# A causal convolution on TensorE: contracting over 64 rows, two channels in opposite halves of the array

## The chip, the cores and the metric

The kernel runs on all 8 cores of one Trainium2 chip. Each core works on 16 of the 128 batch rows, and no core talks to another. The metric is the device time in microseconds of the slowest core. Before the change the median of 3 runs was 226.05 us (225.02 to 226.13). In the profiled execution the time was 225.69 us, and the span of its slowest core (core 6), from its first to its last instruction, was 223.9 us, so that 1.8 us lie around the span. All trace times below are counted from the start of that span.

## The reference

The input is x[128 batch rows, 64 channels, 1024 steps]. Four residual layers follow one another:

```python
x = x + conv(x)       # layer 0: masked causal convolution, one 1024-tap kernel per channel, plus a skip term D
x = x + lora1(x)      # layer 1: rank-16 adapter, one of 8 picked by each batch row's index
x = x + lora2(x)      # layer 2: rank-16 adapter, one of 64 picked likewise
x = x + mix(x)        # layer 3: 64x64 channel mixing and bias, one of 32 picked likewise

# layer 0, for a batch row of length n and channel h:
K = 2 * Re( sum_n Cs[h, n] * exp(dtA[h, n] * t) )     # t = 0..1023, 64 complex modes
y = causal_conv(mask * x, K) + mask * x * D ;  y = mask * y
```

The mask is 1 for the steps below the batch row's length. The reference computes the convolution by an FFT; the kernel computes it as products with a Toeplitz table.

## The kernel before

**Stages.** Up to about 41 us the kernel computes the parameters and the first taps. From about 42 to 175 us it convolves, one channel after another, and beside that it makes the later taps and prepares the adapters. From 178 us on it applies the three adapter and mixing layers to 8 pairs of batch rows and stores them. The last stage isn't touched by the change.

**The taps.** The 64 channels stand in four groups, `GROUPS = ((0, 2), (8, 4), (24, 5), (44, 5))`: group g starts at the first number and has four times as many channels as the second (8, 16, 20, 20). For each group a chain runs over the engines: GpSimd makes the angles (`angles`, L341 and L342) and the decay arguments (L336, L337); VectorE reduces the angles to one turn (`turns`, L627 to L638); ScalarE takes sines and exponentials (`trig`, `decay`); GpSimd weighs the sines (`weigh`, L346, L347); VectorE multiplies them into two factors (`tables`, L650 to L656); TensorE multiplies the factors (`kernel_products`, L819 and L823), with outputs in four column strips of 32; ScalarE and VectorE split the result into a high and a low f16 part (`high_k` L454, `low_k` L660); and `store_k` (L280) writes both to `k_rows` in HBM, 4 DMAs a group.

**The tables.** For each channel `load_toeplitz` (L310, SyncE's queue) reads 64 rows of 4352 bytes from `k_rows`. Each row begins one tap after the row before it, so that the 64 partitions hold a Toeplitz table of 64 rows with 1088 columns, with high and low part side by side. Even channels load the lower 64 partitions and odd ones the upper 64. TensorE contracts over 128 rows, so the other 64 partitions need the same table shifted by 64 taps: `copy_rows` (L687, VectorE) copies 1024 columns from the loaded half into the other. There are `TS` = 10 table slots, and the load of channel h waits until channel h - 10 has been convolved.

**The input.** `x_back` is x with its 128 time steps of a block in reverse on the partitions and (block, batch row) as 128 columns a channel. Chunks of 8 channels are loaded (GpSimd's queue, 512 KB each), `high_x` (L432, ScalarE) rounds them to f16 `xh`, and `low_x` (L351, GpSimd) takes the rest `xl`.

**The convolution** of one channel (`convolve`, L841) has 8 block lags d. For each there are three products, table high by `xh`, table high by `xl`, table low by `xh`, with 128 x 128 weights from the table and 128 - 16 d moving columns. That makes 24 matmuls and 1728 moving columns a channel, and 1536 matmuls in all. Four channels fill one PSUM bank; three banks take turns. `keep` (L707, VectorE) merges a bank with x under the mask, `high_x1` (L480, ScalarE) and `low_x1` (L712, VectorE) split the result for the last stage.

**The order of the work** is written out by hand, each engine having its own list. VectorE's loop runs over 16 banks: a copy, `keep(n)`, three more copies, `low_x1(n - 1)`, and between them the adapter and tap jobs. TensorE runs through the channels; `kernel_products(2)` comes after channel 5 and `kernel_products(3)` after channel 13. Between channels stand four each of `turn_b` (L852), `turn_a` (L860) and `join` (L873), which prepare the adapters. ScalarE issues `store_k` from the same list as its splits. TensorE starts the last stage (L909) when all 16 `low_x1` are done.

Of the kernel before, what the change touches and what calls it, by code (L numbers as in the profile page):

```python
# [6 lines left out]
F32 = mybir.dt.float32  # L7
F16 = mybir.dt.float16
# [5 lines left out]
P = 128  # L14
# [3 lines left out]
H = 64  # L18
# [21 lines left out]
TS = 10  # L40
HALF = P // 2
TW = L + HALF
K_AT = (None, None, 1, 3)
K_AFTER = (None, None, 5, 13)
XHS = 3
CONV_BANKS = 3
# [24 lines left out]
def upper(h):  # L71
    return h % 2
# [31 lines left out]
SPLIT_A = (3, 4, 5, 6, 9, 11, 12, 13)  # L104
GATHER_B, GATHER_A = (5, 7), (6, 8)
K_TABLES = (None, None, 0, 2)
IW_AT = 8


def beside(jobs, n):  # L110

    return [k for k, h in enumerate(jobs) if h // BANK_CH == n]
# [6 lines left out]
def storage(nc, ctx):  # L119
# [26 lines left out]
    m.x_back = sb("x_back", [P, XBS, XC, JB], F32)  # L146
    m.xt = sb("xt", [P, XS * XC // BANK_CH, JB, BANK_CH], F32)
    m.xh = sb("xh", [P, XHS, XC, JB], F16)
    m.xl = sb("xl", [P, XHS, XC, JB], F16)
# [43 lines left out]
def program(nc, x, x_back, par, d_skip, consts, ids, b_tab, a_tab, w_tab, out):  # L193
    V, S, PE, GP = nc.vector, nc.scalar, nc.tensor, nc.gpsimd
    with ExitStack() as ctx:
# [21 lines left out]
        table_copied = sem("table_copied")  # L217
# [19 lines left out]
        def conv_bank(n):  # L237
            return ps[:, n % CONV_BANKS, :]

# [42 lines left out]
        def loaded_rows(h):  # L282
            return slice(HALF, P) if upper(h) else slice(0, HALF)

        with nc.Block() as block:
            @block.sync
            def _(sp):
# [5 lines left out]
                sp.dma_start(m.x_back[:, 0, :, :], x_back[:, 0:XC, :]).then_inc(first_x_back_loaded[0], 16)  # L293
                sp.dma_start(m.const[:, NFIRST:NCONST], consts[:, NFIRST:NCONST]).then_inc(rest_loaded, 16)
                for n in range(1, XBS):
                    sp.dma_start(m.x_back[:, n, :, :], x_back[:, n * XC:(n + 1) * XC, :]).then_inc(first_x_back_loaded[n], 16)
# [8 lines left out]
                def load_toeplitz(h):  # L305

                    if h >= TS:
                        sp.wait_ge(conv_done, h - TS + 1)
                    rows = loaded_rows(h)
                    sp.dma_start(m.toep[rows, h % TS, :, :].rearrange("p t s -> p (t s)"),  # L310
                                 bass.AP(m.k_rows.tensor, (h * KPAD + 1) * 2, [[2, HALF], [1, 2 * TW]])
                                 ).then_inc(toep_loaded[h % TS], 16)

                store_k(sp, 0, (0, 1))
                sp.wait_ge(pad_stored, 16)
                for h in range(H):
                    if h < GROUPS[1][0] and h % GROUPS[0][1] == 0:
                        sp.wait_ge(first_k_stored[h // GROUPS[0][1]], 16)
                    for g in range(1, len(GROUPS)):
                        if h == GROUPS[g][0]:  # L320
                            sp.wait_ge(k_stored, 16 * E * g)
                    load_toeplitz(h)
# [672 lines left out]
```

## Time and profile before

| | |
|---|---|
| median of 3 runs | 226.05 us |
| profiled execution, time / span | 225.69 / 223.9 us |
| spans of the 8 cores | 221.1 to 223.9 us |
| busy: PE, DVE, ACT, POOL | 134.8, 169.0, 70.7, 72.1 us |
| mean granted TensorE clock, core 6 | 0.873 of full speed |
| HBM read, written per core | 31.47 MB, 4.49 MB |

PE is TensorE's matmuls and PEld its weight loads, which run beside them; DVE is VectorE, ACT ScalarE, POOL GpSimd, SP SyncE; a q behind a name is the engine's sequencer, which issues DMAs. In the views below L841 is line 841 of the kernel. A view that says "ps<-xh,toep" names what is written and what is read. Matmuls overlap one another, so the distance from one start to the next is what a matmul costs in a stream, not its own duration. The granted clock is given as a share of 2.4 GHz; 0.5 is 1.2 GHz.

### The profile page before, as it was taken

How to read it: one execution, taken by the hardware profiler on the slowest of the kernel's cores; microseconds unless marked ns; L12 is line 12 of the kernel's file. 1: busy time of each engine (PE TensorE's matmuls, PEld its weight loads, DVE VectorE, ACT ScalarE, POOL GpSimd, SP SyncE). 2: the span in 40 equal slices, each digit the busy share in tenths (PEclk: the TensorE clock that was granted, in tenths of full speed). 3: DMA queues.
4: the chain of work that ended last, by engine and by line, in shares of the span. 5: the costliest groups of instructions: out<-in, count | busy, mean ns of one | idle time of the engine just before them, and what ended most of it. 6: DMA issues, size and time to landing. Idle time of an engine off the chain costs nothing.

```text
span 223.9 us, 5425 instructions; the slowest of 8 cores (221.1 to 223.9 us)
## 1 busy us (share of the span) xinstructions
PE 134.8 (60%) x2352; PEld 117.3 (52%) x2352; DVE 169.0 (75%) x275; ACT 70.7 (32%) x106; POOL 72.1 (32%) x65
## 2 busy tenths in 40 slices
PE   0000100631486519948694996857967399999982
PEld 0000000631486519948694996747966386556640
DVE  1899796999939993999499799699899824554441
ACT  2135053006401831254322224213331134334441
POOL 1578794665681096050063053080000000000000
PEclk9999999995558555996999599997999859999998
DMA  4996149725798635999999999997530001222233
GB/s 106 247 341 154 40 163 217 179 32 149 204 259 205 161 100 121 264 236 236 227 191 273 276 188 257 228 235 177 161 95 3 0 3 74 113 97 94 98 136 145
DMA packets 14010, 36.31 MB, mean 162 GB/s; under 512 B 5346, under 2 KB 5538, under 8 KB 13986
## 3 DMA queue, kind: packets, MB, share of 16 engines
q1 hardware_dynamic: 8850, 25.49, 44.6%
q0 software_dynamic: 2992, 10.23, 16.7%
q10 hardware_dynamic: 2144, 0.25, 0.9%
q8 instruction: 18, 0.29, 0.6%
q14 instruction: 6, 0.05, 0.1%
HBM read 31.47 MB, written 4.49 MB: 161 GB/s over the span
## 4 chain that ended last, share of the span: by engine, by line
DVE 51%; PE 30%; issue 8%; ACT 4%; POOL 2%; DMA 1%; ACTq 1%; SPq 0%; DVEq 0%
DVE toep L687 16%; PE ps L841 8%; DVE a_hl L728 5%; PE ps L939 5%; DVE xt L707 4%; PE ps L897 4%; PE ps L860 3%; PE ps L909 3%; DVE x1l L712 3%; DVE k_rounded L627 3%; DVE k_cu L650 2%; PE ps L944 2%; PE ps L925 2%; PE ps L943 2%; DVE work L574 1%
## 5 line engine op out<-in xcount | busy, mean ns | idle before, releaser
L841 PE MATMUL ps<-xh,toep 128*128 128x128 f16 (+7 forms) x1024 | 72.7, 211 | 28.0 <-DVE toep L687 25.2
L841 PEld LDWEIGHTS ps<-xh,toep 128*128 128x128 f16 x1024 | 68.3, 108 | 29.9 <-issue 15.2
L841 PE MATMUL ps<-xl,toep 128*128 128x128 f16 (+7 forms) x512 | 69.5, 211 | 0.1
L687 DVE COPY toep<-toep 64x2048 f16<-64x2048 f16 x64 | 52.5, 820 | 1.9
L841 PEld LDWEIGHTS ps<-xl,toep 128*128 128x128 f16 x512 | 51.8, 108 | 0.2 <-issue 0.2
L819 PE MATMUL ps<-k_v,k_u 128*32 128x32 f32 x128 | 2.6, 243 | 49.2 <-DVE k_v L656 49.2
L819 PEld LDWEIGHTS ps<-k_v,k_u 128*32 128x32 f32 x128 | 2.1, 153 | 49.4 <-issue 26.9
L480 ACT ACTIVATE x1h<-xt 128x512 f16<-128x512 f32 x16 | 10.0, 628 | 42.3 <-DVE xt L707 42.2
L707 DVE COPY_PREDICATED xt<-mask,ps 128x512 f32<-128x512 uint8 x16 | 11.8, 738 | 14.4 <-PE ps L841 14.1
L351 POOL TENSOR_TENSOR xl<-x_back,xh 128x1024 f16<-128x1024 f32 x8 | 17.2, 2145 | 1.2 <-ACT xh L432 1.1
L370 POOL DMA_DIRECT2D xt<-in_x x5 | 3.0, 608 | 42.0 <-DVE x1l L712 42.0
L728 DVE SCALAR_TENSOR_TENSOR a_hl<-work,a_hl 64x1024 f16<-64x1024 f32 x8 | 14.5, 1818 | 0.2
L712 DVE TENSOR_TENSOR x1l<-xt,x1h 128x512 f16<-128x512 f32 x16 | 12.0, 751 | 0.6
L800 DVE TENSOR_TENSOR ql<-ps,qh 64x128 f16<-64x128 f32 x8 | 2.3, 289 | 13.4 <-ACT qh L538 13.4
L786 DVE TENSOR_TENSOR toep<-ps,toep 128x1024 f16<-128x1024 f32 x8 | 9.7, 1215 | 2.6 <-ACT toep L527 2.5
L542 ACT ACTIVATE toep<-ps,wn 128x512 f32<-128x512 f32 x8 | 5.5, 687 | 17.4 <-PE ps L944 17.4
L527 ACT ACTIVATE toep<-ps 128x1024 f16<-128x1024 f32 x8 | 8.2, 1023 | 8.4 <-PE ps L897 8.4
L860 PE MATMUL ps<-const,work 128*128 128x64 f32 x64 | 9.2, 304 | 2.4 <-DVE btl L717 2.4
L432 ACT ACTIVATE xh<-x_back 128x1024 f16<-128x1024 f32 x8 | 8.4, 1046 | 7.2 <-DMA x_back<-in_x_back 6.1
L807 DVE TENSOR_SCALAR toep<-ps,wn 128x512 f32<-128x512 f32 x8 | 6.0, 750 | 5.6 <-PE ps L944 5.6
L860 PEld LDWEIGHTS ps<-const,work 128*128 128x128 f32 x64 | 8.7, 219 | 2.6 <-issue 2.6
L346 POOL TENSOR_TENSOR k_su<-k_su,par 128x640 f32<-128x640 f32 (+1 forms) x3 | 4.3, 1438 | 17.7 <-ACT k_cu L437 17.7
(134 smaller groups left out, 313.6 us busy)
## 6 DMA issues: line engine op xcount, KB each, us to landing
toep<-k_rows SPq DMA_DIRECT2D x64, 272.0 KB, 6.9
out<-toep SPq DMA_DIRECT2D x8, 512.0 KB, 2.7
x_back<-in_x_back POOLq DMA_DIRECT2D x6, 512.0 KB, 9.5
xt<-in_x POOLq DMA_DIRECT2D x5, 512.0 KB, 8.2
xt<-in_x SPq DMA_DIRECT2D x3, 512.0 KB, 9.7
x_back<-in_x_back SPq DMA_DIRECT2D x2, 512.0 KB, 6.8
const<-in_consts SPq DMA_DIRECT2D x1, 288.0 KB
mix<-in_consts SPq DMA_DIRECT2D x1, 256.0 KB
```

Source lines behind the costliest of these rows:

```text
L351: GP.tensor_tensor(m.xl[:, n % XHS, :, :], m.x_back[:, n % XBS, :, :], m.xh[:, n % XHS, :, :], ALU.subtract).then_inc(xl_ready, 1)
L432: S.activation(m.xh[:, n % XHS, :, :], m.x_back[:, n % XBS, :, :], ACT.Copy).then_inc(xh_ready, 1)
L480: S.activation(by_time(m.x1h, n), x_chunk(n), ACT.Copy).then_inc(x1h_ready, 1)
L687: V.tensor_copy(to, of).then_inc(table_copied, 1)
L707: V.copy_predicated(x_chunk(n), m.mask[:].rearrange("p j b h -> p (j b) h"), conv_bank(n).rearrange("p (h t) -> p t h", h=BANK_CH)).then_i ...
L712: V.tensor_tensor(by_time(m.x1l, n), x_chunk(n), by_time(m.x1h, n), ALU.subtract).then_inc(x1l_ready, 1)
L728: V.scalar_tensor_tensor(m.a_hl[others, p, :], m.a_s[rows, p // 2 % 2, :], A_SCALE, m.a_hl[rows, p, :], ALU.mult, ALU.subtract).then_inc(a ...
L786: V.tensor_tensor(m.xnl[:, p % 2, :], turned(p), m.xnh[:, p % 2, :], ALU.subtract).then_inc(xnl_ready, 1)
L841: last = PE.matmul(to[:, d * B:JB], m.toep[:, h % TS, cols, part], xs[:, slot, h % XC, 0:JB - d * B], start=(d == 0 and part == 0 and xs i ...
L860: last = PE.matmul(turned_a[:, j, :, :], m.a_s[:, k % 2, j * P:(j + 1) * P], const(m, "ident_a").rearrange("p (b l r) -> p b l r", b=4, l= ...
L897: last = PE.matmul(turned(p)[:, j * P:(j + 1) * P], xs[:, j, 2 * p:2 * p + 2, :].rearrange("p b h -> p (b h)"), m.ident[:], start=start, s ...
L939: PE.matmul(ps[:, 4 + half, :], w[:, p, :], xs[:, p % 2, cut], start=(i == 0), stop=False)
```

## The change

The convolution contracts over 64 rows instead of 128. Channels go in pairs q: `channels(q)` gives a low channel, whose table lies in partitions 0 to 63, and the channel four above it, whose table lies in partitions 64 to 127 of the same slot. Each of the two has its own table DMA, as before of 64 rows of 4352 bytes. A table of 64 rows with 1088 columns now serves alone: there are 16 lags of 64 steps, each with three products for each of the two channels. `copy_rows` is gone. The input `x_back` is laid out anew on the host, with the same bytes: 64 reversed steps on each half of the partitions, and 256 columns (half block, block, batch row) a channel. The matmuls of the two channels alternate and go to different PSUM banks. There are 8 table slots of two channels, and 4 banks.

```diff
-TS = 10
+TS = 8
+LAGS = L // HALF
-CONV_BANKS = 3
+CONV_BANKS = (0, 1, 2, 7)
+def channels(q):
+    low = q // BANK_CH * XC + q % BANK_CH
+    return low, low + BANK_CH
+SPLIT_A = (1, 1, 2, 2, 4, 4, 5, 6)
+GATHER_B, GATHER_A = (2, 3), (3, 4)
+K_AFTER = (None, None, 3, 7)
...
+                def load_toeplitz(q):
+                    if q >= TS:
+                        sp.wait_ge(conv_done, q - TS + 1)
+                    for side, h in enumerate(channels(q)):
+                        sp.dma_start(m.toep[HALF * side:HALF * (side + 1), q % TS, :, :].rearrange("p t s -> p (t s)"),
+                                     bass.AP(m.k_rows.tensor, (h * KPAD + 1) * 2, [[2, HALF], [1, 2 * TW]])
+                                     ).then_inc(toep_loaded[q % TS], 16)
...
-                def copy_rows(h):
-                    dve.wait_ge(toep_loaded[h % TS], 16 * (h // TS + 1))
-                    low = m.toep[0:HALF, h % TS, HALF:TW, :].rearrange("p t s -> p (t s)")
-                    high = m.toep[HALF:P, h % TS, 0:L, :].rearrange("p t s -> p (t s)")
-                    to, of = (low, high) if upper(h) else (high, low)
-                    V.tensor_copy(to, of).then_inc(table_copied, 1)
...
+                def convolve(q):
+                    group, i = q // BANK_CH, q % BANK_CH
+                    if i == 0:
+                        pe.wait_ge(xl_ready, group + 1)
+                        if group >= 2:
+                            pe.wait_ge(x1_ready, 2 * (group - 1))
+                    pe.wait_ge(toep_loaded[q % TS], 32 * (q // TS + 1))
+                    slot = group % XHS
+                    for d in range(LAGS):
+                        first = d // 2
+                        cols = slice(HALF * d, HALF * d + P)
+                        of = slice((1 - d % 2) * JB, (2 - d % 2) * JB - first * B)
                         for part, xs in ((0, m.xh), (0, m.xl), (1, m.xh)):
+                            for side in range(2):
+                                rows = slice(HALF * side, HALF * (side + 1))
+                                to = conv_bank(2 * group + side)[:, i * JB + first * B:(i + 1) * JB]
+                                last = PE.matmul(to, m.toep[rows, q % TS, cols, part], xs[rows, slot, i, of],
+                                                 start=(d == 0 and part == 0 and xs is m.xh), stop=(d == LAGS - 1 and part == 1))
                     last.then_inc(conv_done, 1)
```

The hand-written orders now run over 8 groups of 8 channels (4 pairs, two banks). VectorE's list becomes:

```python
                low_k(1)
                turns(2)
                make_mask()
                tables(2)
                for n in range(XCHUNKS):
                    for h in of_group(n):
                        for jobs, do in ((TURN_B, low_b), (TURN_A, low_at), (JOIN, keep_mix)):
                            if h in jobs:
                                do(jobs.index(h))
                    keep(2 * n)
                    keep(2 * n + 1)
                    if n < 2:
                        low_k(n + 2)
                    low_x1(2 * n)
                    low_x1(2 * n + 1)
                    if n == 0:
                        turns(3)
                        tables(3)
                    for p in range(PAIRS):
                        if n == SPLIT_A[p]:
                            low_a(p)
                    if n == IW_AT:
                        add_identity()
```

ScalarE's list has the same shape (`high_x(n + 2)`, the adapter splits, `high_k(n + 2)` and `store_k` for n < 2, two `high_x1`, and at n = 0 `decay(3)` and `trig(3)`). GpSimd's list runs over the 8 groups in the same way. On TensorE `kernel_products(2)` comes after pair 3 (channel 7) and `kernel_products(3)` after pair 7 (channel 15); the adapter jobs keep their places by channel number.

## Rows read from the trace of the kernel before

**Rows 1.** Page: busy time by engine, granted clock and DMA share in 40 slices.
```profile
PE 134.8 (60%) x2352; PEld 117.3 (52%) x2352; DVE 169.0 (75%) x275; ACT 70.7 (32%) x106; POOL 72.1 (32%) x65
...
PEclk9999999995558555996999599997999859999998
DMA  4996149725798635999999999997530001222233
```
**Rows 2.** Page: shares of the chain that ended last, by engine and line.
```profile
DVE 51%; PE 30%; issue 8%; ACT 4%; POOL 2%; DMA 1%; ACTq 1%; SPq 0%; DVEq 0%
DVE toep L687 16%; PE ps L841 8%; DVE a_hl L728 5%; PE ps L939 5%; DVE xt L707 4%; PE ps L897 4%; PE ps L860 3%; PE ps L909 3%; DVE x1l L712 3%; DVE k_rounded L627 3%; DVE k_cu L650 2%; PE ps L944 2%; PE ps L925 2%; PE ps L943 2%; DVE work L574 1%
```
**Rows 3.** Windows: length; busy us (count) of PE, PEld, DVE, ACT, POOL; clock, DMA share, GB/s.
```profile
41.00:178.00 137.00, 93.55 (x1896) 90.73 (x1896) 118.51 (x160) 41.31 (x54) 47.76 (x38) 0.82 0.74 179
...
90.00:155.00 65.00, 49.88 (x955) 48.57 (x953) 56.08 (x72) 21.44 (x26) 18.84 (x15) 0.91 0.99 234
```
**Rows 4.** Waits: who waited for whom, us in total, times, longest.
```profile
PE ps L841 <- DVE toep L687: 25.2, 16, 7.4
...
DVE xt L707 <- PE ps L841: 14.1, 6, 3.4
```
**Rows 5.** Page, groups: the table copies and `keep` (busy, mean ns, idle before).
```profile
L687 DVE COPY toep<-toep 64x2048 f16<-64x2048 f16 x64 | 52.5, 820 | 1.9
...
L707 DVE COPY_PREDICATED xt<-mask,ps 128x512 f32<-128x512 uint8 x16 | 11.8, 738 | 14.4 <-PE ps L841 14.1
```
**Rows 6.** Timeline of PE at full clock, one channel: start us, length us, instruction.
```profile
94.95 0.22 PE L841 MATMUL ps<-xl,toep 128*128 128x128 f16 x1
...
95.63 0.18 PE L841 MATMUL ps<-xl,toep 128*128 128x32 f16 x1
...
95.70 0.17 PE L841 MATMUL ps<-xl,toep 128*128 128x16 f16 x1
...
95.81 0.22 PE L841 MATMUL ps<-xl,toep 128*128 128x128 f16 x1
```
**Rows 7.** The chain that ended last, pieces in order: start us, us, what.
```profile
62.60 0.76 PE ps L819 x40
...
84.94 3.07 PE ps L841 x48
...
153.40 1.08 PE ps L873 x24
...
177.78 0.70 DVE x1l L712
178.53 1.46 PE ps L909 x24
```
**Rows 8.** Timeline of PE: the first convolution matmul, one `turn_b`, one `turn_a`.
```profile
41.88 0.28 PE L841 MATMUL ps<-xh,toep 128*128 128x128 f16 x1
...
92.16 2.03 PE L852 MATMUL ps<-const,b_s 128*128 128x128 f32 x16
...
105.48 2.10 PE L860 MATMUL ps<-const,work 128*128 128x64 f32 x16
```
**Rows 9.** Timeline: `turns(2)` on DVE, first and last of six.
```profile
49.10 0.49 DVE L627 TENSOR_SCALAR k_rounded<-k_tu 128x640 f32<-128x640 f32 x1
...
52.68 0.82 DVE L638 SCALAR_TENSOR_TENSOR k_tv<-k_tv 64x640 f32<-64x640 f32 x1
```
**Rows 10.** Timeline of ACT's queue: `store_k(1)`.
```profile
47.13 1.76 ACTq L280 DMA_DIRECT2D k_rows<-khl  x4
```
**Rows 11.** Page: SP's and ACT's DMA queue, and issues (KB each, us to landing).
```profile
q1 hardware_dynamic: 8850, 25.49, 44.6%
...
toep<-k_rows SPq DMA_DIRECT2D x64, 272.0 KB, 6.9
...
x_back<-in_x_back POOLq DMA_DIRECT2D x6, 512.0 KB, 9.5
```
**Rows 12.** Weight loads at one line, ns min/median/max; 64*128 is 64 rows.
```profile
L925 PEld LDWEIGHTS ps<-qf,mix x16: 182/186/265, 184.1 to 217.1; 64*128 64x128 f32 x16
```

More of the change, by code:

```diff
@@ L66, with first_pair @@
 NIDS = B + QUADS + PAIRS
-def upper(h):
-    return h % 2
+def channels(q):
+    low = q // BANK_CH * XC + q % BANK_CH
+    return low, low + BANK_CH
+def first_pair(g):
+    return min(q for q in range(H // 2) if max(channels(q)) >= GROUPS[g][0])
 def shape_constants():
@@ L102, with of_group @@
 TURN_B, TURN_A, JOIN = (19, 31, 39, 46), (26, 34, 42, 51), (32, 41, 48, 56)
[L104 to L112, printed above, removed]
+SPLIT_A = (1, 1, 2, 2, 4, 4, 5, 6)
+GATHER_B, GATHER_A = (2, 3), (3, 4)
+K_AFTER = (None, None, 3, 7)
+IW_AT = 3
+def of_group(n):
+    return range(n * XC, (n + 1) * XC)
 class Core:
@@ L303, in _ @@
                 sp.dma_start(m.k_rows[:, 0:P, :].rearrange("h z s -> h (z s)"), m.zeros[0:H, :]).then_inc(pad_stored, 16)
[L305 to L312, printed above, removed]
+                def load_toeplitz(q):
[5 more added lines that the diff above has]
+                                     ).then_inc(toep_loaded[q % TS], 16)
                 store_k(sp, 0, (0, 1))
                 sp.wait_ge(pad_stored, 16)
-                for h in range(H):
-                    if h < GROUPS[1][0] and h % GROUPS[0][1] == 0:
-                        sp.wait_ge(first_k_stored[h // GROUPS[0][1]], 16)
+                for q in range(H // 2):
+                    for h in channels(q):
+                        if h < GROUPS[1][0] and h % GROUPS[0][1] == 0:
+                            sp.wait_ge(first_k_stored[h // GROUPS[0][1]], 16)
                     for g in range(1, len(GROUPS)):
-                        if h == GROUPS[g][0]:
+                        if q == first_pair(g):
                             sp.wait_ge(k_stored, 16 * E * g)
-                    load_toeplitz(h)
+                    load_toeplitz(q)
                 rows = out.rearrange("b c t -> (b c) t")
@@ L879, in _ @@
                 kernel_products(1)
-                for h in range(H):
-                    convolve(h)
+                for q in range(H // 2):
+                    convolve(q)
                     for g in range(1, len(GROUPS)):
-                        if h == K_AFTER[g]:
+                        if K_AFTER[g] == q:
                             kernel_products(g)
-                    for jobs, do in ((TURN_B, turn_b), (TURN_A, turn_a), (JOIN, join)):
-                        if h in jobs:
-                            do(jobs.index(h))
+                    for h in (2 * q, 2 * q + 1):
+                        for jobs, do in ((TURN_B, turn_b), (TURN_A, turn_a), (JOIN, join)):
+                            if h in jobs:
+                                do(jobs.index(h))
                 def turn_back(p):
```

121 lines of the change are left out of this document (40 added, 81 removed).

## The prediction

> **What bounds the kernel now.** I read the page first. VectorE is busy for 75% of the span and TensorE for 60% [rows 1]. A mean over the span hides stages, so the chain of waits comes next: VectorE holds 51% of the chain that ended last, and the table copies of L687 alone 16%, twice the share of the convolution's own matmuls [rows 2]. The windows show why. In the 137 us of the convolving stage VectorE is busy 118.5 us, TensorE 93.6 [rows 3]. The waits give the direction: TensorE waits 25.2 us for the copies, and VectorE waits 14.1 us for TensorE in `keep` [rows 4]. The 64 copies cost 52.5 us of VectorE's time, 820 ns on average [rows 5]. So this stage goes at the pace of VectorE's list, (175 - 42) / 64 = 2.1 us a channel, where TensorE in a free stretch makes a channel in 95.81 - 94.95 = 0.86 us [rows 6], or 3.07 / 2 = 1.54 us while the clock is at 1.2 GHz [rows 7]. One more limit is near. From 90 to 155 us the DMA engines have a share of 0.99 at 234 GB/s [rows 3].
>
> **What goes.** 52.5 us of copies leave VectorE. What is left there in the stage is 118.5 - 52.5 = 66 us of 137, so VectorE ceases to be the bound; what it still has is less than TensorE's work, counted next. Its two waits on TensorE's path (the banks and the adapter splits) have slack of several pairs, since the four banks give each group of pairs the time of a whole group.
>
> **What TensorE pays.** A pair has 16 lags x 3 products x 2 channels = 96 matmuls, for 48 of two channels before. Each half of the array streams 3456 columns, what two channels streamed before. The trace of before has no f16 matmul over 64 rows, so the price is bounded from its neighbours.
> - In a warm stream the narrow matmuls, with 128 weight columns each, start 26 ns apart: three steps take 95.70 - 95.63 = 0.07 to 0.08 us [rows 6]. The 128-column ones are some 54 ns apart. If the two halves run at the same time, but each matmul with its weight load still takes 26.5 ns of issue, each product of two costs the larger of 53 ns and its streaming time. That is 6 x 56 + 42 x 53 ns = 2.56 us a pair. At 1.2 GHz the streams of 128, 112, 96 and 80 columns count with 107, 93, 80 and 67 ns: 6 x (107 + 93 + 80 + 67 + 4 x 53) ns = 3.35 us.
> - From below: the products for the taps go to four column strips in turn, and 40 of them take 0.76 us, 19 ns each, at the low clock, less than their streaming alone could take one by one [rows 7]. This is the one place of the trace where strips of the array take turns, and there they overlap. Were the same true here, 96 x 19 ns = 1.8 us, or the columns' 2 x 0.86 = 1.72 us.
> - From above: if the halves don't overlap, 96 matmuls cost as four channels, 4 x 0.86 = 3.44 us warm and 4 x 1.54 = 6.2 us cold.
>
> I take 2.56 us, since the narrow matmuls have the same 128 weight columns as those to come, and since the tap products show that parts of the array overlap. That is 1.28 us a channel, half more than before, but under the 2.1 us at which channels go now.
>
> Two rules of the Trainium skill bear on this place. "TensorEngine Tiling (Array Packing)", Performance Considerations, has each matmul pay about 60 cycles whatever its width, and warns not to tile by a dimension that is small already. That speaks against this change, most of whose products are narrow; at 2.4 GHz it would be 25 ns, and by it the pair costs what I took. "TensorE: Matmul & The Clock Gate", Part 3, says that row tiles overlap and that each further tile adds about 4 ns to the span; by it a pair would cost 2 x 0.86 + 48 x 0.004 = 1.9 us, the second rival below. The strips of [rows 7] agree with an overlap; no row here shows it for rows of the array.
>
> **The sum along TensorE.** The first convolution starts at 41.9 us [rows 8]; nothing ahead of it changes but one copy of 0.7 us that TensorE waits for, which goes into the rounding.
> 1. Pairs 0 to 3: one cold at 3.35 us, three at 2.56: 52.9 us.
> 2. `kernel_products(2)`, about 1.0 us with its skip terms (40 in 0.76 us [rows 7]). It needs `tables(2)`. `turns(2)` starts at about 42.7 instead of 49.1 [rows 9]. From there to the products took 62.6 - 49.1 = 13.5 us before, with four copies and a `keep` in between; without them I take 10: ready at 53. So TensorE is not held up: 53.9 us.
> 3. Pairs 4 to 7, 4 x 2.56: 64.1 us. Their taps are stored from 42.7 instead of 47.1 [rows 10], so their tables load from about 46.5; two tables at 234 GB/s take 2.4 us, and pair 4 is there by 51.
> 4. `kernel_products(3)` needs `tables(3)`. VectorE passes `keep`, `keep`, `low_k(2)`, which waits for ScalarE, and two `low_x1`, which wait for ScalarE's four DMA issues in `store_k(2)` (1.8 us [rows 10]). So `turns(3)` starts at 58.7 and the tables are ready 10 to 13.5 us later; I take 69. TensorE stands for 5 us (bounds 1 and 8) where it now goes on: a new wait. With the products: 70.1 us.
> 5. Pairs 8 to 31: one cold, 23 warm: 62.2 us. `turn_b` 2.03, `turn_a` 2.10 [rows 8] and `join` 1.08 [rows 7], four of each: 20.8 us. Together 153.1 us.
> 6. Tables not there in time and stretches at the low clock: 3 us (bounds 0 and 12, see the first rival). 156.1 us.
> 7. Tail: two `keep` and two `low_x1`, 2 x 0.74 [rows 5] + 2 x 0.70 [rows 7] = 2.9 us, where now a bank is half as much work: 159.0 us.
>
> Before, the last stage starts at 178.5 us [rows 7]. It starts 19.5 us earlier and is itself not changed. Against the profiled execution: 225.69 - 19.5 = 206.2 us; that execution lies 0.36 us under the median of the runs, so against the median it would be 206.5. I say 206.
>
> **The DMA side.** The bytes are the same. After 46.5 us there remain 56 tables of 272 KB [rows 11], and 6 + 5 + 4 transfers of 512 KB for `x_back`, `xt` and the adapters: 23.5 MB, at 234 GB/s 100 us: 147 us, and with the last landing and the last pair about 151. TensorE's sum is 2 to 5 us behind this, so the two limits nearly meet. The VectorE copy was also a buffer: a late table now reaches TensorE directly. The rate may be more than 234 GB/s when asked: the tables' queue moved 25.49 MB in 44.6% of the span, 255 GB/s [rows 11].
>
> **The rivals.**
> - *The DMA engines take over as the bound.* For it: the share of 0.99 already at today's pace [rows 3], and tables that already take 6.9 us to land [rows 11]. Against it: eight slots of two tables are 16 tables ahead, where there were 10. With 200 GB/s the bytes take 117 us; last stage at 46.5 + 117 + 3 + 3 = 169.5, time 216 to 217. Chance 0.13.
> - *The second half of the array costs nearly nothing.* For it: 19 ns a matmul in the tap products [rows 7]. Against it: those have 32 weight columns, not 128. TensorE's sum falls by 32 x 0.7 = 22 us, and the DMA side decides at 151 + 2.9 = 154 less a little if the rate rises: last stage at 150 to 154, time 197 to 201, say 200. Chance 0.20.
> - *The halves don't run together, and the kernel gets slower.* Place: `convolve`; price: 3.44 us a pair instead of 2.56. Against it stands the overlap of the strips [rows 7]; for it, that no row shows two row halves at once, and that a weight load over 64 rows in the last stage takes 186 ns [rows 12] and gains nothing by its fewer rows. Sum: 41.9 + 6.2 + 31 x 3.44 + 2.0 + 20.8 + 3 + 2.9 = 183.4 us, the wait for `tables(3)` being covered. That is 4.9 us later than now, time 230.6. The point from which it decides: 71 us beside the pairs, so (178.5 - 71) / 32 = 3.36 us a pair is break-even. Chance 0.19; with it goes a small chance, 0.03, of something worse, such as weight loads that no longer hide behind the matmul before them.
> - *Nothing comes of it:* a pair at about 3.3 us, or waits of 19 us in all. Chance 0.05.
>
> **How the numbers follow.** The forecast, 206 us with 202 to 211 as its own range (a pair of 2.45 to 2.65 us, the waits of steps 4 and 6), has 0.40. The DMA bound 0.13, the cheap second half 0.20, no overlap 0.19, worse 0.03, nothing 0.05. About 0.5% is what a measurement of this kernel can tell from no change. Faster by over 0.5%: 0.40 + 0.13 + 0.20 = 0.73 and 0.01 from the even case, 0.74. Within 0.5%: 0.05. Slower: 0.21. The range reaches down to 196, below the cheap half, and up to 230, which takes in the DMA case and half of the no-overlap case.
>
> **What the profile after would show.** Right: L687 gone; starts of convolution matmuls some 26 ns apart at full clock, and 2.56 us a pair; VectorE busy about 116 us; TensorE's wait for `k_v` near 65 us, 1 to 8 us long; last stage at 159 us. A DMA bound: TensorE waiting for `toep<-k_rows` by 10 us or more, share near 1 from 60 us on. Cheap half: starts under 20 ns apart. No overlap: wide matmuls of the two halves 54 ns apart, and a pair at 3.4 us. The forecast is wrong if a pair isn't within 2.4 to 2.7 us, or if TensorE's waits in the stage come to more than 15 us.

## The result and the profile after

The changed kernel takes 239.66 us (median of 4 runs, 238.38 to 240.46) beside 226.09 us before (225.02 to 227.1): a ratio of 1.0595 [1.0527, 1.0664]. It is 13.6 us slower where 20 us less were forecast. In the profiled execution (240.46 us) core 6 has the longest span, 238.7 us, as it had before with 223.9.

The page of the changed kernel, after: busy time, granted clock, the instruction queue (packets, MB, share), shares of the chain that ended last, the costliest group, and the tables' transfers.
```profile
PE 141.5 (59%) x3888; PEld 122.0 (51%) x3888; DVE 112.5 (47%) x211; ACT 71.7 (30%) x106; POOL 69.0 (29%) x65
...
PEclk9999999987577575589769975899799958999999
...
q8 instruction: 30, 0.49, 0.9%
...
PE 55%; issue 21%; DVE 18%; POOL 2%; DMA 1%; ACT 1%; SPq 0%; DVEq 0%
...
L829 PE MATMUL ps<-xh,toep 64*128 64x128 f16 (+7 forms) x2048 | 74.2, 209 | 32.3 <-issue 32.3
...
toep<-k_rows SPq DMA_DIRECT2D x64, 272.0 KB, 7.4
```
VectorE has been relieved as meant: 112.5 us for 169.0 [rows 1], and its share of the chain fell from 51% to 18% [rows 2]. In its place stand TensorE, 55% for 30%, and "issue", time in which an engine waited for nothing that the profile shows, 21% of the chain for 8%.

The windows of after (length; busy us and count of PE, PEld, DVE, ACT, POOL; clock, DMA share, GB/s), and below them the one of before up to the start of its last stage:
```profile
90.00:155.00 65.00, 45.85 (x1391) 43.67 (x1393) 18.97 (x27) 15.28 (x19) 15.43 (x13) 0.77 0.82 194
42.00:194.00 152.00, 100.38 (x3420) 95.42 (x3410) 62.38 (x95) 42.22 (x54) 44.26 (x38) 0.80 0.68 163
```
```profile
42.00:178.50 136.50, 92.62 (x1856) 89.89 (x1855) 118.04 (x158) 41.31 (x54) 46.85 (x38) 0.82 0.73 178
```
In 152 us TensorE is now idle for 52. The DMA engines aren't full either: from 90 to 155 us their share is 0.82 at 194 GB/s, where it was 0.99 at 234 [rows 3].

The waits of after, core 6 (who for whom, us in total, times, longest):
```profile
PEld ps L829 <- issue: 44.9, 22, 5.2
PE ps L803 <- DVE k_v L658: 42.3, 3, 27.5
...
PE ps L829 <- issue: 42.0, 22, 5.1
...
DVE xt L701 <- PE ps L829: 18.9, 4, 7.6
```
The matmuls of the convolution stand 22 times for up to 5.1 us without a releaser, and no row has them wait for a table. Where they stand is seen in the chain of after, in order of time (start us, us, what, count of instructions):
```profile
65.00 4.50 issue
69.50 3.75 PE ps L829 x128
73.25 4.09 issue
77.34 3.93 PE ps L829 x128
...
82.63 0.69 PE ps L803 x40
...
110.12 2.37 PE ps L829 x128
112.48 3.56 issue
...
182.97 0.63 PE ps L861 x16
183.59 2.27 PE ps L829 x112
185.86 0.84 issue
186.69 2.57 PE ps L829 x126
189.26 1.16 issue
190.42 0.80 PE ps L829 x46
...
194.03 1.46 PE ps L898 x24
```
The pattern is the number 128. A stretch between two such stops has 128 matmuls (16 + 112 in the one at 182.97; this view has 126 in the next, the raw records 128), whatever the work is: it can begin in the middle of a pair and end in the middle of another. 128 matmuls are 256 instructions, since each has its weight load, and an instruction of the compiled program takes 64 bytes: 16,384 bytes. That is also the size of each packet on the queue "instruction" of the page. TensorE's stream is 305,408 bytes long before and 501,568 after, 18.6 and 30.6 blocks of 16,384. The queue's packets are 18 before and 30 after:
```profile
q8 instruction: 18, 0.29, 0.6%
```
From the raw records of core 6, the packets beside eight of the stops (us). Matmuls and weight loads are counted; with the one or two waits that stand among them it is 256 instructions each time:
```
TensorE stops   resumes   length   matmuls and loads    packet of 16,384 bytes
    65.00        69.49     4.50         255              66.87 to  68.13
    73.25        77.33     4.08         256              74.87 to  76.01
    85.99        91.07     5.08         254              88.66 to  89.68
    94.75        99.46     4.70         256              96.08 to  97.70
   112.48       116.03     3.55         256             113.38 to 114.62
   181.76       182.97     1.20         254             180.39 to 181.62
   185.86       186.69     0.84         256             184.06 to 185.24
   189.26       190.42     1.16         256             187.82 to 189.13
```
Such a stop ends 1.2 to 1.8 us after a packet has landed, and on none of the eight cores does TensorE enter a block less than 1.0 us after the landing of its packet. In the last three rows the tables have all been loaded and the DMA engines are free: the next packet starts 1.1 us after TensorE has resumed, takes 1.2 to 1.3 us, and TensorE resumes 1.3 to 1.5 us after its end. So one block takes 3.7 us (179.26, 182.97, 186.69, 190.42), while its 128 matmuls take 2.5 to 2.9. While tables stream, the packet can start much later: at 96.08, 5.0 us after the resume at 91.07, and at 74.87, 5.4 us after that at 69.49, where the block took 7.8 us (69.49 to 77.33). Over the stage and the cores a block takes 5.4 us on average.

In all that follows a stop is the idle time of TensorE right before such a block of 256 instructions, where the block's packet landed less than 2 us earlier, from 42 us on. The stops come to 45.8 us on core 6 and to 38.6 on average over the cores. Before, the same count gives 2.7 us on core 6 and 2.9 on average: a block lasted 9.2 us there, and none of the stage less than 5.8.

### The profile page after: what moved, and what is told of

The parts are those of the page before. It is cut to its first block, busy times and chain, and to the rows that moved or that the text cites. A ratio compares the mean times of both kernels' runs of the same rounds, so it can differ in the third digit from the quotient of the medians.

```text
span 238.7 us, 8427 instructions; the slowest of 8 cores (228.7 to 238.7 us)
## 1 busy us (share of the span) xinstructions
PE 141.5 (59%) x3888; PEld 122.0 (51%) x3888; DVE 112.5 (47%) x211; ACT 71.7 (30%) x106; POOL 69.0 (29%) x65
## 4 chain that ended last, share of the span: by engine, by line
PE 55%; issue 21%; DVE 18%; POOL 2%; DMA 1%; ACT 1%; SPq 0%; DVEq 0%
PE ps L829 27%; PE ps L840 5%; PE ps L928 4%; PE ps L848 4%; PE ps L886 4%; DVE k_rounded L629 3%; PE ps L898 3%; PE ps L861 2%; DMA const<-in_consts 1%; PE ps L933 1%; PE ps L932 1%; PE ps L914 1%; DVE mask L678 1%; DVE work L576 1%; DVE k_tu L630 1%
## 5 line engine op out<-in xcount | busy, mean ns | idle before, releaser
L829 PE MATMUL ps<-xh,toep 64*128 64x128 f16 (+7 forms) x2048 | 74.2, 209 | 32.3 <-issue 32.3
L829 PEld LDWEIGHTS ps<-xh,toep 64*128 64x128 f16 x2048 | 68.4, 105 | 35.9 <-issue 34.7
L829 PE MATMUL ps<-xl,toep 64*128 64x128 f16 (+7 forms) x1024 | 71.7, 209 | 9.7 <-issue 9.7
L829 PEld LDWEIGHTS ps<-xl,toep 64*128 64x128 f16 x1024 | 54.8, 105 | 10.2 <-issue 10.2
L711 DVE TENSOR_TENSOR btl<-ps,bth 128x1024 f16<-128x1024 f32 x4 | 4.9, 1224 | 38.4 <-ACT bth L465 26.8
L701 DVE COPY_PREDICATED xt<-mask,ps 128x512 f32<-128x512 uint8 x16 | 10.7, 722 | 18.9 <-PE ps L829 18.9
L483 ACT ACTIVATE x1h<-xt 128x512 f16<-128x512 f32 x16 | 9.8, 631 | 29.8 <-DVE xt L701 21.4
L465 ACT ACTIVATE bth<-ps 128x1024 f16<-128x1024 f32 x4 | 4.1, 1026 | 37.3 <-PE ps L840 37.3
L358 POOL DMA_INDIRECT b_s<-in_b_tab,idx x4 | 4.1, 1028 | 26.0 <-PE ps L840 20.7
L840 PE MATMUL ps<-const,b_s 128*128 128x128 f32 x64 | 11.4, 352 | 0.0
L840 PEld LDWEIGHTS ps<-const,b_s 128*128 128x128 f32 x64 | 10.7, 260 | 0.1
L722 DVE SCALAR_TENSOR_TENSOR a_hl<-work,a_hl 64x1024 f16<-64x1024 f32 x8 | 9.8, 1220 | 1.4 <-ACT a_hl L479 1.3
```

What stands on the lines that cost most here:

```text
L483: S.activation(by_time(m.x1h, n), x_chunk(n), ACT.Copy).then_inc(x1h_ready, 1)
L701: V.copy_predicated(x_chunk(n), m.mask[:].rearrange("p j b h -> p (j b) h"), conv_bank(n).rearrange("p (h t) -> p t h", h=BANK_CH)).then_i ...
L722: V.scalar_tensor_tensor(m.a_hl[others, p, :], m.a_s[rows, p // 2 % 2, :], A_SCALE, m.a_hl[rows, p, :], ALU.mult, ALU.subtract).then_inc(a ...
L829: last = PE.matmul(to, m.toep[rows, q % TS, cols, part], xs[rows, slot, i, of], start=(d == 0 and part == 0 and xs is m.xh), stop=(d == LA ...
L840: last = PE.matmul(turned_table[:, j, :], m.b_s[:, k % 2, j * P:(j + 1) * P], const(m, "ident_b"), start=True, stop=True)
```

## The experiments

In the expectations, F is this theory: TensorE runs out of instructions, and the next block comes over the busy DMA engines. The other letters are rivals, named there. One set: the cost is a price of the array or of issuing for the many small matmuls, or a wait for tables that the profile doesn't show. Times are medians beside the kernel before on the same chip.

**1. No table traffic after the first eight slots.** The tables of pairs 8 to 31 are left out; their matmuls run on old ones. TensorE's program hardly changes.
```diff
-                    load_toeplitz(q)
+                    if q < TS:
+                        load_toeplitz(q)
...
-                    pe.wait_ge(toep_loaded[q % TS], 32 * (q // TS + 1))
+                    if q < TS:
+                        pe.wait_ge(toep_loaded[q % TS], 32)
```


> The changed kernel, but table DMAs are issued only for pairs 0 to 7; pairs 8 to 31 use what the 8 slots hold (so the convolution of later channels is with the wrong taps). TensorE's instructions are the same. Theory F (the changed kernel is held by the fetching of TensorE's own instructions: its stream is twice as long, comes in blocks of 256 instructions, and a block is asked for only when the one before it has begun; 3.7 us a block when the DMA engines are free, 7 to 8 us when they are full): with the table traffic gone TensorE still stops after every 254 to 256 instructions, but for about 1 us and not for 4 to 5; waits put down to issue fall from 42 us to 15 to 25 us, time 205 to 222 us. Rival T (TensorE waits for late tables): the stops vanish (under 3 us in all), and the last stage starts near 150 us, time about 197 us.

210.69 us (before 226.89), ratio 0.9298 [0.9208, 0.9388]. Page and waits of this kernel:
```profile
q8 instruction: 30, 0.49, 1.0%
```
```profile
PE ps L831 <- issue: 17.5, 13, 2.9
```
The stops don't go, they shrink: 21.4 us on average for 38.6, and a block takes 4.4 us for 5.4. So no wait for a table makes them, but the tables' traffic makes them longer. The convolving stage (42 us to its last matmul, mean of the cores) is 27 us shorter: 17 us are stops, and for 10 us less TensorE is busy with the same matmuls, at a higher mean clock.

**2. A third of the convolution's matmuls.** Only the products of the high parts are computed, 32 matmuls a pair; all tables are loaded.
```diff
-                        for part, xs in ((0, m.xh), (0, m.xl), (1, m.xh)):
+                        for part, xs in ((0, m.xh),):
...
```


> The changed kernel with one product of three (table high by x high alone; the two others, which carry the low parts, are left out): 32 matmuls a pair instead of 96, the same table DMAs and waits. Theory F: 8 instruction blocks for the convolution instead of 24, so the time falls to 196 to 210 us, where the table transfers or the taps' chain set the pace; stops still come after about 256 instructions where TensorE doesn't wait for data. Rival T (late tables set the pace): the time stays above 230 us.

202.46 us, ratio 0.8937 [0.8836, 0.9037], with 14 packets and 2 us of stops. Its waits name the next bound:
```profile
PE ps L829 <- DMA toep<-k_rows: 30.3, 17, 6.8
```
Now TensorE waits for tables. 22% of its chain are their transfers and 18% the stores of the taps before them. So about 202 us is the next bound in this order of the work; that the rate of the DMA engines alone sets it isn't shown. It is close to the forecast, 206, but it is reached only with two thirds of the matmuls left out.

**3. The kernel before with 48 no-ops behind each channel**, to lengthen the stream and nothing else.
```diff
+                    for _ in range(48):
+                        PE.nop(nofuse=True, hint="pad")
```


> The kernel before with 48 empty instructions (no-operations) on TensorE after each channel, which makes its instruction stream as long as the changed kernel's (502 KB against 305 KB) with the same matmuls, copies and DMAs. Theory F: TensorE stops after every 256 instructions as in the changed kernel, time 238 to 255 us. Rival R (it is the 64-row matmuls or the new order of the work that costs): no change, 225 to 229 us; the empty instructions by themselves cost less than 1 us a channel and lie within TensorE's idle time.

391.89 us, ratio 1.7299 [1.7107, 1.749]. Both expectations missed: TensorE stands for about 2.6 us behind most channels, where the 48 no-ops are. In the raw records they follow one another every 71 ns. The no-op's own price drowned the question. One thing can still be read: there are 30 packets as in after, but a block lasts 11.3 us (median), and every one is entered 2.9 us or more after its packet, so that none makes a stop. The length of the stream alone does not make the stops.

**4. The kernel before without its copies from channel 10 on.** The half of each table that a copy would fill keeps old values.
```diff
+                    if h >= TS:
+                        return
...
-                    pe.wait_ge(table_copied, h + 1)
+                    if h < TS:
+                        pe.wait_ge(table_copied, h + 1)
+                    else:
+                        pe.wait_ge(toep_loaded[h % TS], 16 * (h // TS + 1))
```


> The kernel before, with the VectorE copies made only for channels 0 to 9; later channels use the copied half that an earlier channel left in the slot (so half of their taps are wrong). DMAs and matmuls are the same. It is what the removal of copies is worth while TensorE's stream stays short. Theory F: 12 blocks of instructions for the convolution at 7 to 8 us each and adapters, so the last stage starts at 150 to 160 us, time 198 to 209 us. Rival T (the table DMAs bound what is left): the same start or later, but then TensorE's waits are for the tables and not stops after 256 instructions; above 215 us would be against F.

211.31 us, ratio 0.9327 [0.9219, 0.9436], 2 us above the range of F. So 54 of the 64 copies cost 15.6 us. Even here the stops grow, from 2.9 to 12.6 us on average, since TensorE now passes its blocks faster (8.3 us each for 9.2):
```profile
PE ps L846 <- issue: 13.9, 7, 4.2
```
So the gain meant by the change is real. After takes 28 us more than this (239.7 against 211.3), with 26 us more of stops (38.6 against 12.6).

**5. The same with each matmul cut into two halves of its columns:** the stream as long as after's, with contraction over 128 rows as before.
```diff
-                            last = PE.matmul(to[:, d * B:JB], ..., xs[:, slot, h % XC, 0:JB - d * B],
+                            for cut in range(2):
+                                n_cols = (JB - d * B) // 2
+                                mv = slice(cut * n_cols, (cut + 1) * n_cols)
+                                last = PE.matmul(to[:, d * B + cut * n_cols:d * B + (cut + 1) * n_cols], ...
...
```


> The kernel before without copies beyond channel 9 (as in the run e4; half of the later channels' taps are wrong), and each of its 128-row matmuls cut into two of half as many columns: 48 matmuls a channel, TensorE's stream as long as the changed kernel's (502 KB), the streamed columns the same, no 64-row matmul and the old order of work. An instruction pair can't start faster than every 26 ns, so a channel takes TensorE at least 1.3 us instead of 0.86. Theory F (instruction blocks of 256, one asked for ahead): stops after every 254 to 256 instructions as in the changed kernel, time 226 to 245 us against e4's 211. Rival R (the 64-row matmuls or the new order cost the time): only the 26 ns floor counts, 64 x 0.45 = 29 us of array time, most of it in what are now waits: 211 to 222 us.

243.7 us in the profiled run (before 225.35), 32 us above experiment 4. The stops are 18.9 us, 6 more than there. Most of the rest is the array, which is busy for 28 us more in the stage: matmuls over all rows start no closer than 25 to 26 ns in [rows 6], so 48 of them take 1.25 us a channel, where 0.86 were needed: 64 x 0.4 = 25 us, an estimate. The time lies in F's range and outside the rival's, but with two causes in it, the larger one not F's, that is weak evidence.

**6. After, with the halves in turn:** first all lags of the lower half, then all of the upper.
```diff
-                    for d in range(LAGS):
+                    for side in range(2):
+                        for d in range(LAGS):
...
```


> The changed kernel with the two halves of the array used one after the other: all 48 matmuls of the lower channel of a pair, then the 48 of the upper one. Instructions, DMAs and result are the same; only the order differs, so matmuls of the two halves can't overlap. In the changed kernel's trace a pair takes 1.75 us in a free stretch, so the halves overlap there; without overlap it would be 3.4 us. Theory F: a block of 256 instructions then takes 4.6 us to execute instead of 2.3, still less than the 7 to 8 us that its successor takes to come while the DMA engines are full: the time rises by 0 to 20 us, to 240 to 260 us. Rival A (the array's own time sets the pace): 32 x 1.7 = 54 us more, near 290 us.

280.06 us, ratio 1.2442 [1.2329, 1.2556], between the expectations and in neither. The windows of core 0:
```profile
41.00:232.00 191.00, 185.23 (x3432) 182.78 (x3432) 64.37 (x96) 42.25 (x54) 44.90 (x38) 0.94 0.55 131
100.00:120.00 20.00, 20.00 (x294) 19.75 (x292) 1.85 (x3) 1.02 (x1) 3.76 (x3) 1.00 0.60 162
```
TensorE is busy for 185 of 191 us; with 21 us for the adapters' products that is 5.1 us a pair. The stream has the same length and the same 30 packets, yet the stops are down to 3.0 us. Both expectations had a pair at 3.4 us. The fastest take 3.3 us, but many of the wide matmuls go at half that pace (last section), which is why F's range was missed. That the stops are gone is the clearest sign that the many instructions cost no stops by themselves: a block takes 6.6 us here, longer than the next one needs to come. And it shows that the halves do overlap in after, where the fastest pairs take 1.74 us.

**7 and 8. The kernel before, with a part of its copies on ScalarE:** one in four channels, and two in four (`ACT_OWN`), from channel 4 on.
```diff
+ACT_OWN = (1, 3)
+def by_act(h):
+    return h >= BANK_CH and h % BANK_CH in ACT_OWN
...
+                    for h in range(BANK_CH * (n + 1), min(H, BANK_CH * (n + 2))):
+                        if by_act(h):
+                            act.wait_ge(toep_loaded[h % TS], 16 * (h // TS + 1))
+                            S.activation(*halves_of(h), ACT.Copy).then_inc(act_copied, 1)
...
```


> The kernel before with one in four table copies (channels 7, 11, 15, ...) moved to ScalarE, which has time; 15 copies of about 1.9 us there, 15 x 0.82 = 12 us less on VectorE. All results as before, TensorE's stream as before. Theory F says that a lighter VectorE pays as long as TensorE's stream stays short, up to the 211 us of the run without copies: 214 to 221 us. Rival T (tables and DMA are the bound behind VectorE): 223 us or more.

> As the run before it, with two in four copies (odd channels from 5 on) on ScalarE: 30 copies, 25 us less on VectorE, 57 us more on ScalarE, which is then busy for about 98 of the stage's 115 us and may be late with its splits. 209 to 219 us by theory F; more than the one-in-four version if ScalarE's list becomes the wait.

219.13 us, ratio 0.973 [0.9674, 0.9787], and 217.39 us, ratio 0.9623 [0.955, 0.9695]. Both hit. The second is the fastest version that computes the whole reference: 8 us under the kernel before and 22 under the change. Its page and waits:
```profile
PE 131.0 (61%) x2352; PEld 114.5 (53%) x2352; DVE 143.5 (67%) x245; ACT 126.6 (59%) x136; POOL 72.1 (33%) x65
...
q8 instruction: 18, 0.29, 0.6%
```
```profile
PEld ps L862 <- issue: 19.3, 8, 4.2
...
PE ps L862 <- DVE toep L705: 17.2, 5, 7.4
```
VectorE is 25.5 us lighter, ScalarE 55.9 heavier, and TensorE's stream is as long as before. The waits for instructions appear here too (8.6 us of stops on average), and 18% of its chain are DMAs. It stays 6 us above experiment 4.

**9. After with fewer instructions and the same columns.** From the second lag on, the products of the high weights with both parts of x are one matmul of twice the columns: 66 matmuls a pair for 96. The two parts fall into columns of their own, so that the sums are wrong.
```diff
-                        for part, xs in ((0, m.xh), (0, m.xl), (1, m.xh)):
+                        for part, xs in ((0, m.xh), (0, m.xl), (1, m.xh)) if d == 0 else ((0, None), (1, m.xh)):
...
+                                if xs is None:
+                                    n_cols = 2 * (JB - first * B)
...
```


> The changed kernel with fewer TensorE instructions for the same streamed columns: from the second lag on, the two products that have the same weights (table high by x high and by x low) are one matmul of twice the columns, 66 matmuls a pair instead of 96, TensorE's stream 379 KB instead of 502 KB. The merged matmul writes its second half of columns beside the first instead of adding to it, so the sums are wrong; tables, DMAs and waits are as in the changed kernel. Theory F: 16 to 17 blocks for the convolution instead of 24, stops of 28 us instead of 41, and 3 to 6 us less array time where narrow matmuls hit the 26 ns floor: 216 to 230 us. Rival A (streamed columns and the low clock set the time): 233 us or more.

217.58 us (before 226.73), ratio 0.9605 [0.9576, 0.9635]: 22 us less than after, with the same columns through the array, the same tables and the same DMAs of data. F's range is hit and the rival's missed. The page has 23 packets for 30, and the stops are 24.6 us for 38.6. TensorE is also busy for 10 us less in the stage, where F had 3 to 6: fewer narrow matmuls, and more at the full clock. So 14 of the 22 us are stops.
```profile
PE 132.0 (62%) x2928; PEld 111.7 (52%) x2928; DVE 114.3 (54%) x211; ACT 71.4 (34%) x106; POOL 69.3 (33%) x65
```

**10. After with four slots for tables instead of eight**, so that SP can't run as far ahead.
```diff
-TS = 8
+TS = 4
```


> The changed kernel with 4 table slots of two channels instead of 8 (8 tables ahead instead of 16). Instructions and bytes are the same; fewer table DMAs can stand in the DMA queues at a time. Theory F, with the time that a block of instructions takes to come set by what stands ahead of it in the DMA queues: the blocks come sooner, stops fall from about 41 us to 25 to 38, and the time is 228 to 240 us as long as tables are not late. Rival T (tables are late): fewer ahead make it worse, 243 us or more.

233.67 us, ratio 1.0303 [1.026, 1.0346]. Half of the buffers make the kernel 6 us faster than eight do (its slowest run, 234.2, lies below after's fastest, 238.4), which is the opposite of what a shortage of tables would give. A block takes 5.2 us for 5.4, and the stops are 35.2 us for 38.6. That fewer tables queue ahead of an instruction block would explain it, but it is argued and not shown: the packets start only 0.2 us sooner on average (2.3 us after the block before is entered, for 2.5).

**11 and 12. A complete kernel built on experiment 9:** the two parts of x are summed apart in PSUM (64 matmuls a pair), VectorE copies one sum and adds the other; with eight slots and with four.
```diff
...
+                                to = sums(i // 2)[:, side, i % 2, :, first * B:JB]
+                                if part == 0:
+                                    PE.matmul(to, m.toep[rows, q % TS, cols, 0], m.xhl[rows, :, slot, i, of],
+                                              start=(d == 0), stop=(d == LAGS - 1), skip_group_check=True)
...
+                        link(V.tensor_copy(m.conv[:], both[:, :, :, 1, :]))
+                        V.tensor_tensor(m.conv[:], both[:, :, :, 0, :], m.conv[:], ALU.add).then_inc(half_kept, 1)
...
```


> The merged matmuls of the run e9 made right: table high by (x high and x low) is one matmul of twice the columns into two sums side by side, table low by x high goes to the first, and VectorE adds the second sum to the first before the masked merge. 64 matmuls a pair instead of 96, TensorE's stream 371 KB; VectorE has 48 short instructions more, about 20 us, in its idle time. Theory F: as e9, whose stream is 2% longer, plus at most 1 us at the end of the stage: 214 to 222 us, so faster than both kernels. Against F: 233 us or more.

> The run before it with 4 table slots of two channels instead of 8. In the changed kernel that took 6 us off. If it does so by letting the blocks of instructions come sooner, there is less to win with two thirds of the blocks: 1 to 5 us below the version with 8 slots. With a faster TensorE the tables may now be late: then 1 to 5 us above it.

230.25 us, ratio 1.0229 [1.0162, 1.0296], a miss by 8 us; and 227.48 us, ratio 1.0053 [1.0025, 1.0082], 3 us less, as in experiment 10. The stops did fall, to 13.1 us and 8.5, with 22 packets. But two sums fill the banks twice as fast, so that TensorE now depends on VectorE every half group, and VectorE's list has the tap tables in it. Its timeline on core 3 of experiment 11:
```profile
76.43 0.83 DVE L655 TENSOR_TENSOR k_cu<-k_cu,k_su 128x640 f32<-128x640 f32 x1 [2.38 <-POOL k_cu L353]
77.29 0.82 DVE L659 TENSOR_TENSOR k_u<-k_cu,k_eu 128x640 f32<-128x640 f32 x1
78.03 0.82 DVE L661 TENSOR_TENSOR k_v<-k_tv,k_ev 128x640 f32<-128x640 f32 x1
78.76 0.69 DVE L705 COPY conv<-ps 128x512 f32<-128x512 f32 x1
79.48 0.69 DVE L706 TENSOR_TENSOR conv<-ps,conv 128x512 f32<-128x512 f32 x1
```
The copy that frees a bank (L705) comes only behind the chain for the taps. On this core TensorE stands for 13.1 us in six waits for such a copy and sum, and for 10.8 us in two waits for the tap tables. VectorE is busy for 151.1 us again, and TensorE's waits other than for blocks are 27 us on average in experiment 11 and 33 in 12, where after had 4.5. The change was meant to get VectorE out of TensorE's way; this version put it back.

## Why the prediction was wrong, by its own steps

**Right.** The copies are gone and VectorE is busy for 112.5 us (116 said). The DMA bytes are the same. The first convolution starts at 42.4 us (41.9 said). The tail, from the end of the last matmul (191.2) to the last stage (194.0), is 2.8 us (2.9 said).

**The price of a pair: the mechanism half right, the size too high.** The forecast took 2.56 us, with a floor of 26.5 ns for each matmul at issue. The timeline of after at full clock shows that two halves that take turns share that floor (neighbouring matmuls are joined, xl with xl and xh with xh):
```profile
110.72 0.20 PE L829 MATMUL ps<-xh,toep 64*128 64x32 f16 x4
110.78 0.17 PE L829 MATMUL ps<-xl,toep 64*128 64x16 f16 x2
110.80 0.20 PE L829 MATMUL ps<-xh,toep 64*128 64x16 f16 x4
...
110.95 0.22 PE L829 MATMUL ps<-xl,toep 64*128 64x128 f16 x2
111.01 0.28 PE L829 MATMUL ps<-xh,toep 64*128 64x128 f16 x4
111.12 0.22 PE L829 MATMUL ps<-xl,toep 64*128 64x128 f16 x2
```
Six narrow matmuls pass in 110.80 - 110.72 = 0.08 us, 13 ns each, and six wide ones in 111.12 - 110.95 = 0.17 us, 28 ns each. In the raw records, which have whole nanoseconds, two narrow ones of the two halves pass in 25 ns and two wide ones in 55, just what one over all rows takes in before. The second half starts 4 ns behind the first and costs the stream nothing. The 4 ns agree with those that the Trainium skill has for a further tile ("TensorE: Matmul & The Clock Gate", Part 3). The 60 cycles for each matmul of the Trainium skill, "TensorEngine Tiling (Array Packing)", Performance Considerations, which the forecast named, would be 25 ns, and the trace has half of that for each. So the fastest pairs take 1.74 us: the price of the second rival. At 1.2 GHz (128 matmuls in the block at 77.34, 3.93 us) it is 2.9 us, where 3.35 were said. With this price alone the forecast would have come out 26 us lower still (32 x 0.82): the number missed by more than the result shows.

**Steps 2 to 4.** The tables for `kernel_products(2)` were ready at 56.0, not 53. The wait before `kernel_products(3)` (5 us said) didn't come: TensorE, late from its stops, arrived at 82.6 instead of 64 and found them there.

**The step that failed is step 6,** "Tables not there in time and stretches at the low clock: 3 us (0 to 12)". It was the place for all that keeps TensorE idle between its matmuls and for the low clock, and it had to hold 46 us of stops for instruction blocks and some 20 us of low clock. On core 6, from 42 us to the start of the last stage:
```
            length    busy    stops for blocks   other waits of TensorE
before      136.5     92.6          2.7                41.2
after       152.0    100.4         45.8                 5.8
difference   15.5     +7.8        +43.1               -35.4
```
The 35 us of waits, the copies above all, did go, as forecast. The stops took them and more. The 7.8 us are for the most part the clock: warm, a pair costs what two channels did (1.74 us for 1.72), and a block that takes 2.37 us at 2.4 GHz takes 3.93 at 1.2 GHz, where it often is behind a stop. At full clock the work of the stage would be 32 x 1.74 + 20.8 + 2.0, about 79 us, an estimate. So the sum closes at the start of the last stage: 42 us, 79 of work, 21 more of busy time, most of it the low clock, 46 of stops, 3 of other waits and a tail of 2.8 make 194.

Could it have been foreseen? The doubling was in the forecast's own first line on TensorE, 96 matmuls for 48, but was priced in array time alone. The waits of before have two rows at L841 that I didn't follow:
```profile
PEld ps L841 <- issue: 15.4, 9, 3.4
...
PE ps L841 <- issue: 2.7, 3, 1.3
```
The first looks larger than the matter is; the 2.7 us of the second are the three stops at a block of before, and of the 8% of "issue" in the chain [rows 2] the pieces at 96.74 and 108.19 us, 2.2 us, begin at such stops. They and the queue of 18 packets say how long a block lasted: 9.2 us on average. With the forecast's 2.56 us a pair, a block would last 1.33 x 2.56 = 3.4 us, and the shortest that the trace of before has in the stage is 5.8. The Trainium skill speaks of the fetch as well ("Runtime: NRT & Kernel Launch", Instruction fetch mechanics): blocks of 16 KiB, 256 instructions, the next fetched while the current one runs. The trace agrees with that. The same section of the Trainium skill calls the cost of crossing into a block mostly hidden; here it is 38.6 us on average, so in this case the measurement decides against it.

**The rivals.** The slower one named the wrong cause. It was to cost 3.44 us a pair because the halves don't overlap; experiment 6 made that case on purpose and it cost 40 us more than the kernel after, a part of it by the slow pace of wide matmuls. The cheap second half had the right price, and still the wrong time, 200 us, by the same missing term. The DMA engines as a bound were not it either: no convolution matmul waits for a table on core 6, and fewer table slots made it faster (experiment 10). They come in another way, as the road on which the instructions travel. Experiment 2 shows the tables as the next bound: with a third of the matmuls they decide, at about 202 us.

**What stays open.** The test that would have lengthened the stream by itself (experiment 3) was drowned by its own no-ops. The cause rests on the count of 256, the packets that end each stop, experiment 9 (fewer instructions, same columns), experiment 6 (same instructions, slower blocks) and experiment 1 (same instructions, free DMA engines). Why the packet starts at once in some blocks and 6 us late in others (0.6 to 6.5 us on core 6) wasn't shown beyond its going with the tables' traffic.

## What to carry to other kernels

Count the instructions of an engine, not only their busy time. A change that halves the work of each matmul and doubles their number is paid for in the stream: here, where TensorE stood for each one, a block of 256 instructions took 3.4 to 3.7 us with free DMA engines, and 5.4 on average over the stage, and the array must have that much to do with it. When "issue" stands in the chain of a busy engine, count the instructions between two such stops before pricing anything else. And to take work from the engine that bounds, look first for one with time to spare: 30 of the 64 copies on ScalarE gave 3.8% without one more matmul.

## What the runs showed of the hardware

- More buffers can cost time: eight table slots against four made the kernel 6 us slower (experiment 10), and 3 us in experiments 11 and 12. The stops for instructions shrank with the slots, by 3.4 and 4.6 us.
- Two row halves of the array that take turns run two f16 matmuls of 128 columns in 55 ns and two of 16 to 48 columns in 25, each what one over all rows takes.
- No-ops on TensorE followed one another every 71 ns (experiment 3), where narrow matmuls with their weight loads start every 25.
- In experiment 6 the 128-column matmuls started further apart than the granted clock explains: on core 0 the clock of 100 to 120 us is 1.00, while at 122 us one starts 0.31 us after the other for three wide ones, 103 to 107 ns each, the pace of 1.2 GHz. The timeline:
```profile
122.25 0.31 PE L829 MATMUL ps<-xl,toep 64*128 64x128 f16 x1
122.35 0.42 PE L829 MATMUL ps<-xh,toep 64*128 64x128 f16 x2
122.56 0.31 PE L829 MATMUL ps<-xl,toep 64*128 64x128 f16 x1
```
One half alone isn't the reason: on core 7 of the same run, whose clock reads 1.00 from 60 to 200 us, matmuls of 112 columns start 49 ns apart in two thirds of the cases and 93 in one third, and on core 0 more than half of them take 93. What sets the slow pace while the clock reads 1.00 stays open.
